# A recommender interaction kernel in fp32 split matmuls: four product tiles go through a PSUM bank, layer 2 runs per slab, loads follow their buffer's last reader

## The chip, the cores and the metric

One core of a Trainium2 chip. The metric is the device time of one execution in microseconds, from the first to the last instruction of the program with what lies around them. Before the change it was measured three times.

## What is computed

A compressed interaction network of three layers on x of shape (2048 samples, 32 fields, 32 dims). The last dimension d is carried along and summed at the end; every layer is a matmul over all pairs of rows:

```python
z = jnp.einsum('bhd,bmd,ohm->bod', h, x, W.reshape(O, H, F))
z = jax.nn.relu(z + b[None, :, None])
if i < n_layers - 1:
    half = O // 2
    h, direct = (z[:, :half, :], z[:, half:, :])
else:
    direct = z
```

The first two layers have 128 outputs, of which 64 go on as h and 64 straight to the result; the third has one. The output is (2048, 129): the sums over d of all direct parts. Inputs and result are fp32.

## The kernel before, in words

**Tiles.** The columns are (sample, dim), 2048 x 32 = 65536 of them, cut into NC = 128 chunks of C = 512; four chunks (BUFS) are a slab. The first slab and the last are written out, the 30 between them run in a loop, with a step of four chunks. Rotated copies of x hold row (r + t) mod 32 opposite each row of h, so that a product of h and a copy gives 32 pairs for each of four groups of rows: `xlo` holds copies 0 to 3 (one buffer per chunk of a slab), `xhi` copies 4 to 7 (two buffers). They come by DMA from a table `x_rows` in HBM, which holds x twice over with the fields as rows; SyncE writes it slab by slab from the input, in runs of 128 bytes.

**Layer 0.** ScalarE copies x of a chunk from `x4` (SBUF) to the PSUM bank `xps`; VectorE multiplies it with `xlo` into `prod0` (four tiles, L579); TensorE takes four plain fp32 matmuls (L367) and two more on `prod16r`, which holds the pairs at distance 16 for the whole slab, high half and low half (L370, L371). `prod16` is made once per slab by VectorE (`product16` L627, `low16` L633) with ScalarE's rounding in between (`round16` L493).

**Layer 1.** ScalarE writes relu(z0) into the PSUM banks `ha` (two of them, L476) and `hb` (one, L481, with the quarters swapped) and its direct half into `direct` (L486). VectorE multiplies the banks with `xlo` and `xhi` into sixteen tiles `prod1` of 128 x 512 (L590), in five units. Each product is split for TensorE: ScalarE casts it to fp32r (`prodh`, L465), and prod1 - prodh is the low part `prodl` (L213). GpSimd makes it for four units, two tiles (1024 columns) at a time, and VectorE for the third unit, all four tiles (2048 columns) at once. TensorE takes three passes for each tile (L378): high weights with high and with low product, low weights with the high product. `s_used` of a unit tells ScalarE that its `prodh` may be overwritten, `s_lo` tells VectorE that its `prod1` may be.

**Layer 2**, chunk by chunk: relu(z1) goes to `h2` (L503, two halves of 256 columns), two matmuls on 128 columns give u (L401), VectorE multiplies with `xq` (L603), one matmul sums over the rows (L407), ScalarE writes relu of four numbers per partition to `zlast` (L511). `reduce` (L607) sums the direct rows over d.

**Order.** Every engine has one queue in program order; the order is written out by hand. VectorE in a step: layer 0 of chunk c + 1, five products of c, the low part of the third unit, then layer 2 and the reduce of c - 2. TensorE is about a chunk behind and puts layer 0 of c + 2 between two units. ScalarE has the casts of c in the order of the products, the copy of x for c + 2, relu(z0) of c + 1, and relu(z1) of c - 1 last. SyncE's `load(c)` waits until ScalarE has copied x of chunk c - 1 (`s_xps`), then issues four loads of `xhi` for chunk c - 2, four of `xlo` and one of `x4` for c, and the two of `xq` for c - 4; the copy of the next slab goes ahead of the first chunk's loads (L224) and the pairs' loads behind the third's.

## Time and profile before

| | us |
|---|---|
| median of 3 runs | 2247.89 (2240.66 to 2249.98) |
| the profiled execution | 2247.25 |
| its span in the profile | 2245.4 |
| TensorE matmul, busy | 2073.1 (92%) |
| VectorE, busy | 2098.1 (93%) |
| GpSimd, busy | 2005.8 (89%) |
| ScalarE, busy | 1920.1 (86%) |
| DMA queue of SyncE | 69.0% of 16 engines, 345.07 MB |

Busy time counts an instruction from its start to its end, waits in the middle of it too; matmul ends are modelled, so that rows of matmuls overlap and their starts are what to go by. In rows of a timeline a number in square brackets is the idle time before the instruction and what ended it; "x4" merges four instructions and their duration is that of all. In the rows DVE is VectorE, ACT is ScalarE, PE is TensorE and POOL is GpSimd; `prod` stands for prod0, prod1 and prod16 alike, `x` for x4, `z` for z0 and z1. A row of busy time by stretch has the stretch, its length, the busy us of PE, PEld (weight loads), DVE, ACT and POOL, each with its number of instructions, the granted TensorE clock as a share of full speed, the DMA engines' busy share and GB/s.

### The profile page before, as it was taken

The numbers are of one execution on the slowest core, as the hardware profiler recorded it, in microseconds if no ns is written. First come the engines' busy times: TensorE is split into PE (matmuls) and PEld (weight loads), VectorE is DVE, ScalarE is ACT, GpSimd is POOL, SyncE is SP. The second block draws the span as 40 slices with busy tenths as digits, with TensorE's granted clock in tenths as the row PEclk, the third lists the DMA queues.
The fourth block names the chain that finished last, engine by engine and source line by source line (L and its number), as shares of the span: only waits on it lengthen the run. The fifth ranks groups of instructions, "written<-read, shape, count | busy, mean of one in ns | idle before, by whom it ended". The sixth has DMA issues, their size and how long they took to land.

```text
span 2245.4 us, 29995 instructions
## 1 busy us (share of the span) xinstructions
PE 2073.1 (92%) x8240; PEld 1454.1 (65%) x8240; DVE 2098.1 (93%) x1239; ACT 1920.1 (86%) x2602; POOL 2005.8 (89%) x780
## 2 busy tenths in 40 slices
PE   4899999999999999999999999999999999999997
PEld 2566666666666666666666766666666666666666
DVE  5889999999999999999999999999999999999996
ACT  3888898888998888998888988888989889988895
POOL 1889999889999899998999999999989899988997
PEclk8999999999999999999999999999999999999998
DMA  7677677667766776776776776776776677677661
GB/s 166 136 160 159 155 164 158 153 149 158 166 156 153 161 158 147 169 157 150 165 160 156 168 156 150 164 162 155 164 157 154 153 157 168 154 157 162 145 151 41
DMA packets 323502, 346.82 MB, mean 154 GB/s; under 512 B 150688, under 2 KB 167072, under 8 KB 323360
## 3 DMA queue, kind: packets, MB, share of 16 engines
q1 hardware_dynamic: 322608, 345.07, 69.0%
q10 hardware_dynamic: 880, 1.59, 0.2%
q8 instruction: 6, 0.10, 0.0%
q14 instruction: 8, 0.07, 0.0%
HBM read 345.52 MB, written 17.83 MB: 162 GB/s over the span
## 4 chain that ended last, share of the span: by engine, by line
SPq 31%; DMA 22%; ACT 15%; issue 14%; PE 11%; POOL 6%; DVE 1%; ACTq 0%; DVEq 0%; POOLq 0%
DMA x<-x_rows 17%; SPq L224 11%; ACT prodh L465 8%; SPq L268 8%; PE z L378 7%; SPq L250 6%; POOL prodl L213 6%; SPq L239 4%; DMA xhi<-x_rows 4%; PE z L367 3%; ACT ha L476 2%; ACT xps L437 2%; DMA x_rows<-in_r_x_dram 1%; ACT hb L481 1%; ACT direct L486 1%
## 5 line engine op out<-in xcount | busy, mean ns | idle before, releaser
L213 POOL TENSOR_TENSOR prodl<-prod,prodh 128x1024 fp32r<-128x1024 f32 x768 | 2004.6, 2647 | 222.0 <-ACT prodh L465 221.9
L465 ACT CAST prodh<-prod 128x1024 fp32r<-128x1024 f32 x1024 | 1022.3, 1047 | 116.7 <-DVE prod L590 72.3
L378 PE MATMUL z<-prodh,w1Th 128*128 128x512 f32 x2048 | 836.6, 409 | 17.0 <-POOL prodl L213 16.9
L378 PE MATMUL z<-prodl,w1Th 128*128 128x512 f32 x2048 | 805.7, 393 | 0.0
L378 PE MATMUL z<-prodh,w1Tl 128*128 128x512 f32 x2048 | 805.6, 393 | 0.0
L367 PE MATMUL z<-prod,w0T 128*128 128x512 f32 x1024 | 471.4, 604 | 46.9 <-ACT direct L486 45.5
L378 PEld LDWEIGHTS z<-prodh,w1Th 128*128 128x128 f32 x2048 | 388.0, 189 | 132.0 <-POOL prodl L213 31.6
L378 PEld LDWEIGHTS z<-prodh,w1Tl 128*128 128x128 f32 x2048 | 388.1, 189 | 86.1
L378 PEld LDWEIGHTS z<-prodl,w1Th 128*128 128x128 f32 x2048 | 389.1, 190 | 71.8
L213 DVE TENSOR_TENSOR prodl<-prod,prodh 128x2048 fp32r<-128x2048 f32 x128 | 417.8, 3264 | 3.1 <-ACT prodh L465 3.1
L590 DVE TENSOR_TENSOR prod<-ha,xhi 128x2048 f32<-128x2048 f32 x128 | 292.0, 2281 | 84.3 <-issue 83.5
L367 PEld LDWEIGHTS z<-prod,w0T 128*128 128x128 f32 x1024 | 196.2, 194 | 255.4 <-issue 227.6
L481 ACT ACTIVATE hb<-z,biases_and_qsel 32x512 f32<-32x512 f32 x512 | 329.8, 644 | 8.1
L590 DVE TENSOR_TENSOR prod<-hb,xhi 128x1024 f32<-128x1024 f32 x256 | 300.2, 1212 | 3.0 <-POOL prodl L213 3.0
L579 DVE TENSOR_TENSOR prod<-xps,xlo 128x2048 f32<-128x2048 f32 x128 | 291.6, 2278 | 11.8 <-ACT xps L437 11.8
L590 DVE TENSOR_TENSOR prod<-ha,xlo 128x2048 f32<-128x2048 f32 x128 | 291.6, 2278 | 0.9 <-ACT ha L476 0.9
L590 DVE TENSOR_TENSOR prod<-hb,xlo 128x2048 f32<-128x2048 f32 x128 | 291.6, 2278 | 0.0
L437 ACT COPY xps<-x 128x512 f32<-128x512 f32 x128 | 75.7, 591 | 140.9 <-DMA x<-x_rows 139.3
L476 ACT ACTIVATE ha<-z,biases_and_qsel 64x512 f32<-64x512 f32 x256 | 165.7, 647 | 1.7
L503 ACT ACTIVATE h<-z,biases_and_qsel 64x256 f32<-64x256 f32 x256 | 120.0, 469 | 13.4 <-PE z L378 8.6
L407 PE MATMUL uz<-biases_and_qsel,v 128*128 128x4 f32 x256 | 42.3, 236 | 79.9 <-DVE v L603 79.9
L407 PEld LDWEIGHTS uz<-biases_and_qsel,v 128*128 128x128 f32 x256 | 44.0, 190 | 109.7 <-DVE v L603 104.2
(53 smaller groups left out, 831.2 us busy)
## 6 DMA issues: line engine op xcount, KB each, us to landing
xlo<-x_rows SPq DMA_DIRECT2D x512, 256.0 KB
xhi<-x_rows SPq DMA_DIRECT2D x512, 256.0 KB, 4.7
x<-x_rows SPq DMA_DIRECT2D x128, 256.0 KB
x_rows<-in_r_x_dram SPq DMA_DIRECT2D x62, 256.0 KB, 10.4
xa<-x_rows SPq DMA_DIRECT2D x64, 128.0 KB
xb<-x_rows SPq DMA_DIRECT2D x64, 128.0 KB
xq<-x_rows SPq DMA_DIRECT2D x256, 32.0 KB
out_dram<-prod SPq DMA_DIRECT2D x1, 1032.0 KB, 4.6
```

The source lines that it names most:

```text
L213: return eng.tensor_tensor(prodl[:, part, :], prod1[:, part, :], prodh[:, part, :].bitcast(F32), ALU.subtract)
L224: sp.dma_start(slab_rows(i)[F * half:F * half + F], slab_in[i]).then_inc(s_slab, 16)
L250: sp.dma_start(xhi[Q * q:Q * q + Q, k, :, :], windows(xrows[4 * T0 + q:4 * T0 + q + F, bass.ds(c * C, C)])).then_inc(s_xhi[k], 16)
L268: sp.dma_start(xq[2 * Q * j:2 * Q * j + 2 * Q, k, :], cols[j]).then_inc(s_xq[k], 16)
L367: nc.tensor.matmul(z0[:, :], w0T[:, t, :], prod0[:, t, :], start=(t == 0), stop=False)
L378: mm = nc.tensor.matmul(z, w, p, start=first and t == FIRST[n] and m == 0, stop=last and t == FIRST[n + 1] - 1 and m == len(passes) - 1)
L437: nc.scalar.copy(xps[:, :], x4[:, :]).then_inc(s_xps, 1)
L465: nc.scalar.copy(prodh[:, part, :], prod1[:, part, :]).then_inc(s_hi[n], 1)
L476: last = nc.scalar.activation(h1[0][k % 2][H * half:H * half + H, :], z0[0:H, :], RELU, bias=b0s[0:H, :])
L481: last = nc.scalar.activation(h1[1][k % 2][Q * q:Q * q + Q, :], z0[s:s + Q, :], RELU, bias=b0s[s:s + Q, :])
L579: nc.vector.tensor_tensor(prod0[:, :, :], xps[:, :].unsqueeze(1).broadcast_to([P, T0, C]), xlo[:, k, :, :], ALU.mult).then_inc(s_p0, 1)
L590: nc.vector.tensor_tensor(prod1[:, tiles(n), :], h1[ab][k % 2][:, :].unsqueeze(1).broadcast_to([P, count, C]), rotated_x(k, t0, count), AL ...
```

## The change

**Four tiles through a bank.** The sixteen tiles are now eight units: P and R (four tiles each, with `xhi`), Q and S (two each, copies 2 and 3 of `xlo`), and A, B, C, D (one each, copies 0 and 1). P, Q, A, B use `ha`, the others `hb`. The products of A to D are written to a PSUM bank `dp`, which took the place of the second `ha`; ScalarE casts from it, and VectorE subtracts the cast from it. The bank is used four times per chunk, so each product waits for the subtract before it. GpSimd makes the low parts of P, Q, R and S, two tiles at a time, six instructions per chunk as before, and VectorE no longer makes that of a four tile unit. `product16` and `low16` move from VectorE to GpSimd, into the third chunk of a slab.

**Relu of layer 0.** The outputs are held in the other order, so that one activation writes all 128 rows to `direct`, and `ha` and `hb` are copies from there.

**Layer 2 per slab.** `h2` collects four chunks as two rows of 512 columns in two halves of the partitions; u is two matmuls of 512 columns, the product is 512 wide, the sum gives four rows (one per chunk) of 512 columns, relu and a reduction over d follow on these four partitions, and the 16 numbers per chunk go by a small DMA to a table in HBM, at the end from there to `z2c`, a row per chunk, and into the output tile.

**Loads.** Each load waits for the last reader of its buffer: `x4` of c + 3 for the copy of c + 2, `xhi` of c + 2 for R's product of c, `xlo` of c + 4 for D's product of c, `xq` once per slab for the slab's product. The slab copy is issued two slabs ahead. In the prologue the first `xhi` goes ahead of the pairs, and the first loads of `x4` go each ahead of their chunk's `xlo`, or behind it for the third.

Cut to its core (the weights' preparation, semaphores and the output's layout are left out):

```diff
+    FIRST = {"P": 0, "R": 4, "Q": 8, "S": 10, "A": 12, "B": 13, "C": 14, "D": 15}
+    COUNT = {"P": 4, "R": 4, "Q": 2, "S": 2, "A": 1, "B": 1, "C": 1, "D": 1}
+    TILE0 = {"P": 4, "R": 4, "Q": 2, "S": 2, "A": 0, "B": 1, "C": 0, "D": 1}
+    SIDE = {"P": 0, "R": 1, "Q": 0, "S": 1, "A": 0, "B": 0, "C": 1, "D": 1}
+    LOWS = {"P": 2, "R": 2, "Q": 1, "S": 1, "A": 1, "B": 1, "C": 1, "D": 1}
+    NPROD = 12
...
+        h1 = [ps("ha", [P, C]), ps("hb", [P, C])]
...
+        dp = ps("dp", [P, C])
...
+            def load_x4(c):
+                cols = xrows[0:F, bass.ds(c * C, C)]
+                sp.dma_start(x4[:, :], cols.unsqueeze(0).broadcast_to([4, F, C])).then_inc(s_x4, 16)
...
+            def store_z2(g):
+                sp.wait_ge(s_z2s, g + 1)
+                sp.dma_start(z2rows[bass.ds(BUFS * g, BUFS), :], z2s[0:BUFS, :]).then_inc(s_z2d, 16)
+            def step(i, k):
+                c = BUFS * i + k
+                if k == 0 and (not known(i) or i + 1 < NS):
+                    sp.wait_ge(s_slab, 32 * i + 64)
+                    if not known(i) or i + 2 < NS:
+                        copy_slab(i + 2)
+                if not known(c) or c + 3 < NC:
+                    sp.wait_ge(s_xps, c + 3)
+                    load_x4(c + 3)
+                if not known(c) or c + 2 < NC:
+                    sp.wait_ge(s_p1["R"], c + 1)
+                    load_hi(c + 2, k)
+                if not known(c) or c + BUFS < NC:
+                    sp.wait_ge(s_dp, 4 * c + 4)
+                    load_lo(c + BUFS, k)
+                if k == 0 and (not known(i) or i + 1 < NS):
+                    sp.wait_ge(s_p16, i + 1)
+                    load_pairs(i + 1)
+                if k == 2:
+                    if not known(i) or i >= 1:
+                        sp.wait_ge(s_v, i)
+                    load_xq(i)
+                if k == 3 and (not known(i) or i >= 1):
+                    store_z2(i - 1)
...
+            def product16(g):
+                pool.wait_ge(s_x16, 64 * (g + 1))
+                nc.gpsimd.tensor_tensor(prod16[:, :], xa[:, :], xb[:, :], ALU.mult).then_inc(s_p16, 1)
+            def low16(g):
+                pool.wait_ge(s_h16, g + 1)
+                half = slice(P // 2, P)
+                nc.gpsimd.tensor_tensor(prod16r[half, :], prod16[half, :], prod16r[half, :].bitcast(F32),
+                                        ALU.subtract).then_inc(s_l16, 1)
...
             def step(i, k):
                 c = BUFS * i + k
-                for n in MADE:
-                    if UNITS[n][3] == "pool":
-                        for j, part in enumerate(parts(n)):
-                            pool.wait_ge(s_hi[n], LOWS[n] * c + j + 1)
-                            low_half(nc.gpsimd, part).then_inc(s_lo[n], 1)
+                pairs = k == 2 and (not known(i) or i + 1 < NS)
+                if pairs:
+                    product16(i + 1)
+                low("P", 0, c)
+                low("Q", 0, c)
+                low("P", 1, c)
+                if pairs:
+                    pool.wait_ge(s_lo["P"], LOWS["P"] * c + 2)
+                    low16(i + 1)
+                    pool.wait_ge(s_l16, i + 2)
+                low("R", 0, c)
+                low("R", 1, c)
+                low("S", 0, c)
...
+            def layer2_u(g):
+                pe.wait_ge(s_h2, BUFS * g + BUFS)
+                if not known(g) or g >= 1:
+                    pe.wait_ge(s_z2, g)
+                for j in range(2):
+                    mm = nc.tensor.matmul(uz[H * j:H * j + H, :], w2s[:, :], h2[:, j, :], start=True, stop=True)
+                mm.then_inc(s_u, 1)
+            def layer2_sum(g):
+                pe.wait_ge(s_v, g + 1)
+                nc.tensor.matmul(uz[0:BUFS, :], qsel[:, :], v[:, :], start=True, stop=True).then_inc(s_zT, 1)
...
+            def step(i, k):
+                c = BUFS * i + k
+                later = not known(i) or i >= 1
                 if not known(c) or c >= 2:
...
+                unit("Q", c, k, first=True)
+                unit("C", c, k)
+                unit("B", c, k)
+                if k == 1 and later:
+                    layer2_sum(i - 1)
+                unit("A", c, k)
+                unit("P", c, k)
+                if not known(c) or c + 2 < NC:
+                    layer0(c + 2, (k + 2) % BUFS, i + (k + 2) // BUFS)
+                unit("R", c, k)
+                unit("S", c, k)
+                if k == 0 and later:
+                    layer2_u(i - 1)
+                unit("D", c, k, last=True)
...
+            def cast(n, j, c):
+                if j == 0:
+                    act.wait_ge(s_p1[n], c + 1)
+                    if not known(c) or c >= 1:
+                        act.wait_ge(s_used[n], c)
+                nc.scalar.copy(prodh[:, part(n, j), :], prod1[:, part(n, j), :]).then_inc(s_hi[n], 1)
+            def cast_dp(n, c):
+                act.wait_ge(s_dp, 4 * c + "ABCD".index(n) + 1)
+                if not known(c) or c >= 1:
+                    act.wait_ge(s_used[n], c)
+                nc.scalar.copy(prodh[:, FIRST[n], :], dp[:, :]).then_inc(s_dh, 1)
...
+            def out0(c, k):
+                act.wait_ge(s_z0, c + 1)
+                if not known(c) or c >= BUFS:
+                    act.wait_ge(s_sum, c - BUFS + 1)
+                nc.scalar.activation(direct[:, k, :], z0[:, :], RELU, bias=b0s[:, :]).then_inc(s_r0, 1)
+            def copy_ha(c, k):
+                act.wait_ge(s_r0, c + 1)
+                if not known(c) or c >= 1:
+                    act.wait_ge(s_dp, 4 * c - 2)
+                for half in range(2):
+                    last = nc.scalar.copy(h1[0][H * half:H * half + H, :], direct[H:O, k, :])
+                last.then_inc(s_ha, 1)
+            def copy_hb(c, k):
+                if not known(c) or c >= 1:
+                    act.wait_ge(s_dp, 4 * c)
+                for q in range(4):
+                    s = H + Q * ((q + 1) % 2)
+                    last = nc.scalar.copy(h1[1][Q * q:Q * q + Q, :], direct[s:s + Q, k, :])
+                last.then_inc(s_hb, 1)
...
+            def out1(c, k, g):
+                act.wait_ge(s_used["D"], c + 1)
+                if not known(g) or g >= 1:
+                    act.wait_ge(s_u, g)
+                z = z1[k % 2]
+                row = H * (k % 2)
+                nc.scalar.activation(h2[row:row + H, k // 2, :], z[0:H, :], RELU, bias=b1s[0:H, :]).then_inc(s_h2, 1)
+                nc.scalar.activation(direct[H:O, k, :], z[H:O, :], RELU, bias=b1s[H:O, :]).then_inc(s_z1r, 1)
+            def out2(g):
+                act.wait_ge(s_zT, g + 1)
+                nc.scalar.activation(z2, uz[0:BUFS, :], RELU, bias=b2s[0:BUFS, :]).then_inc(s_z2, 1)
+            def step(i, k):
+                c = BUFS * i + k
+                cast_dp("A", c)
+                if k == 2 and (not known(i) or i >= 1):
+                    out2(i - 1)
+                cast("P", 0, c)
+                cast("Q", 0, c)
+                cast_dp("B", c)
+                if not known(c) or c + 2 < NC:
+                    copy_x(c + 2)
+                if not known(c) or c + 1 < NC:
+                    out0(c + 1, (k + 1) % BUFS)
+                cast("P", 1, c)
+                if k == 2 and (not known(i) or i + 1 < NS):
+                    round16(i + 1)
+                cast_dp("C", c)
+                cast("R", 0, c)
+                cast("S", 0, c)
+                cast_dp("D", c)
+                if not known(c) or c + 1 < NC:
+                    copy_ha(c + 1, (k + 1) % BUFS)
+                cast("R", 1, c)
+                if not known(c) or c + 1 < NC:
+                    copy_hb(c + 1, (k + 1) % BUFS)
+                if not known(c) or c >= 1:
+                    out1(c - 1, (k - 1) % BUFS, i + (k - 1) // BUFS)
...
+            def mult(n, c, k):
                 if not known(c) or c >= 1:
-                    dve.wait_ge(s_zT, c)
-                nc.vector.tensor_tensor(v[:, :], u, xq[:, k % 2, :], ALU.mult).then_inc(s_v, 1)
+                    dve.wait_ge(s_lo[n], LOWS[n] * c)
+                nc.vector.tensor_tensor(prod1[:, tiles(n), :],
+                                        h1[SIDE[n]][:, :].unsqueeze(1).broadcast_to([P, COUNT[n], C]),
+                                        x_of(n, k), ALU.mult).then_inc(s_p1[n], 1)
+            def mult_dp(n, c, k):
+                if n != "A":
+                    dve.wait_ge(s_lo["ABCD"["ABCD".index(n) - 1]], c + 1)
+                elif not known(c) or c >= 1:
+                    dve.wait_ge(s_lo["D"], c)
+                nc.vector.tensor_tensor(dp[:, :], h1[SIDE[n]][:, :], xlo[:, k, TILE0[n], :],
+                                        ALU.mult).then_inc(s_dp, 1)
+            def low_dp(n, c):
+                dve.wait_ge(s_dh, 4 * c + "ABCD".index(n) + 1)
+                nc.vector.tensor_tensor(prodl[:, FIRST[n], :], dp[:, :], prodh[:, FIRST[n], :].bitcast(F32),
+                                        ALU.subtract).then_inc(s_lo[n], 1)
+            def layer2(g):
+                dve.wait_ge(s_u, g + 1)
+                dve.wait_ge(s_xq, 16 * g + 16)
+                nc.vector.tensor_tensor(v[:, :], uz[:, :], xq[:, :], ALU.mult).then_inc(s_v, 1)
+            def reduce2(g):
+                dve.wait_ge(s_z2, g + 1)
+                if not known(g) or g >= 1:
+                    dve.wait_ge(s_z2d, 16 * g)
+                nc.vector.tensor_reduce(z2s[0:BUFS, :], z2.rearrange("k (b d) -> k b d", d=D), AX_X,
+                                        ALU.add).then_inc(s_z2s, 1)
             def reduce(c, k):
...
             def step(i, k):
                 c = BUFS * i + k
-                more = k == BUFS - 2 and (not known(c) or c + BUFS < NC)
+                later = not known(i) or i >= 1
                 if not known(c) or c + 1 < NC:
                     layer0(c + 1, (k + 1) % BUFS, i + (k + 1) // BUFS)
-                if more:
-                    product16(i + 1)
-                layer1(c, k, i)
-                if more:
-                    low16(i + 1)
+                dve.wait_ge(s_ha, c + 1)
+                mult_dp("A", c, k)
+                dve.wait_ge(s_xhi[k % 2], 64 * (BUFS // 2 * i + k // 2 + 1))
+                mult("P", c, k)
+                mult("Q", c, k)
+                low_dp("A", c)
+                mult_dp("B", c, k)
+                dve.wait_ge(s_hb, c + 1)
+                mult("R", c, k)
+                if k == 2 and later:
+                    reduce2(i - 1)
+                low_dp("B", c)
+                mult_dp("C", c, k)
+                mult("S", c, k)
+                low_dp("C", c)
+                mult_dp("D", c, k)
+                if k == 1 and later:
+                    layer2(i - 1)
                 if not known(c) or c >= 2:
-                    layer2(c - 2, (k - 2) % BUFS, i + (k - 2) // BUFS)
                     reduce(c - 2, (k - 2) % BUFS)
...
+                low_dp("D", c)
```

## Rows read from the trace of the kernel before

**Rows 1.** Busy time by stretch, one slab in the middle.

```profile
1069.70:1137.70 68.00, 63.25 (x256) 44.18 (x255) 64.64 (x37) 59.33 (x81) 62.73 (x26) 1.00 0.70 157
```

**Rows 2.** Waits over the whole span: total us, times, longest; last the queue of SyncE.

```profile
ACT xps L437 <- DMA x<-x_rows: 139.3, 63, 7.9
...
DVE prod L590 <- issue: 83.5, 31, 5.1
...
SPq L250 <- ACT xps L437: 661.1, 94, 11.8
```

**Rows 3.** Timeline of VectorE, one chunk: start us, duration us.

```profile
1001.45 2.28 DVE L579 TENSOR_TENSOR prod<-xps,xlo 128x2048 f32<-128x2048 f32 x1
...
1010.24 2.34 DVE L590 TENSOR_TENSOR prod<-hb,xhi 128x1024 f32<-128x1024 f32 x2
1012.50 4.43 DVE L213 TENSOR_TENSOR prodl<-prod,prodh 128x2048 fp32r<-128x2048 f32 x1
1016.86 0.28 DVE L603 TENSOR_TENSOR v<-uz,xq 128x128 f32<-128x128 f32 x1
1017.06 0.67 DVE L607 TENSOR_REDUCE sums<-direct 128x512 f32 x1
1017.65 2.27 DVE L579 TENSOR_TENSOR prod<-xps,xlo 128x2048 f32<-128x2048 f32 x1
```

**Rows 4.** Timeline of VectorE: its once-per-slab product in slabs 1 and 31.

```profile
76.67 0.99 DVE L627 TENSOR_TENSOR prod<-xa,xb 128x512 f32<-128x512 f32 x1 [1.98 <-DMA xb<-x_rows]
...
2123.39 2.22 DVE L627 TENSOR_TENSOR prod<-xa,xb 128x512 f32<-128x512 f32 x1
```

**Rows 5.** By line: duration ns min/median/max, first and last start; last a GpSimd timeline row.

```profile
L213 DVE TENSOR_TENSOR prodl<-prod,prodh x127: 2278/3154/9131, 69.2 to 2215.2; 128x2048 fp32r<-128x2048 f32 x127
...
L213 POOL TENSOR_TENSOR prodl<-prod,prodh x765: 2346/2409/4502, 58.9 to 2226.4; 128x1024 fp32r<-128x1024 f32 x192
...
L627 DVE TENSOR_TENSOR prod<-xa,xb x32: 693/2233/2415, 31.9 to 2123.4; 128x512 f32<-128x512 f32 x32
...
L633 DVE TENSOR_TENSOR prod16r<-prod,prod16r x32: 689/2742/2775, 33.3 to 2138.2; 64x512 fp32r<-64x512 f32 x32
...
1002.95 4.75 POOL L213 TENSOR_TENSOR prodl<-prod,prodh 128x1024 fp32r<-128x1024 f32 x2
```

**Rows 6.** Timeline of TensorE, from layer 0 to layer 0.

```profile
1005.49 3.59 PE L367 MATMUL z<-prod,w0T 128*128 128x512 f32 x8
...
1009.38 0.39 PE L378 MATMUL z<-prodh,w1Th 128*128 128x512 f32 x1
...
1013.24 0.39 PE L378 MATMUL z<-prodh,w1Tl 128*128 128x512 f32 x1
1013.56 0.44 PE L401 MATMUL uz<-h,w2s 128*64 128x128 f32 x4
1013.93 0.50 PE L378 MATMUL z<-prodh,w1Th 128*128 128x512 f32 x1
...
1021.11 3.59 PE L367 MATMUL z<-prod,w0T 128*128 128x512 f32 x8
```

**Rows 7.** Timeline of ScalarE, in a middle chunk and while the weights are made.

```profile
12.55 0.59 ACT L454 CAST w16h<-z 128x512 fp32r<-128x512 f32 x1 [0.27 <-PE z L347]
...
1009.21 2.00 ACT L465 CAST prodh<-prod 128x1024 fp32r<-128x1024 f32 x2
1011.23 0.59 ACT L437 COPY xps<-x 128x512 f32<-128x512 f32 x1
...
1015.59 2.62 ACT L481 ACTIVATE hb<-z,biases_and_qsel 32x512 f32<-32x512 f32 x4
```

**Rows 8.** Timeline of the queue of SyncE: a slab copy.

```profile
1024.34 8.82 SPq L224 DMA_DIRECT2D x_rows<-in_r_x_dram  x2
```

**Rows 9.** Timeline of ScalarE: the first step's copy, and the last relu of layer 1.

```profile
41.15 0.59 ACT L437 COPY xps<-x 128x512 f32<-128x512 f32 x1 [7.88 <-DMA x<-x_rows]
...
2231.13 0.95 ACT L503 ACTIVATE h<-z,biases_and_qsel 64x256 f32<-64x256 f32 x2 [8.63 <-PE z L378]
```

More of the change, by code:

```diff
@@ L265, in load_xq @@
[L265 to L277 removed]
+            def load_xq(g):
+                cols = xrows[0:F, bass.ds(g * BUFS * C, BUFS * C)].rearrange("f (k n) -> k f n", n=C)
+                sp.dma_start(xq[:, :], cols).then_inc(s_xq, 16)
@@ L289, in _ @@
[L289 to L301 removed]
+            load_lo(2, 2)
@@ new lines, in _ @@
+            sp.wait_ge(s_xps, 2)
+            load_x4(2)
+            load_lo(3, 3)
+            for k in range(BUFS):
+                step(0, k)
+            with sp.Fori(1, NS - 2) as i:
+                for k in range(BUFS):
+                    step(i, k)
+            for i in (NS - 2, NS - 1):
+                for k in range(BUFS):
+                    step(i, k)
+            last = BUFS * (NS - 1)
+            sp.wait_ge(s_z2d, 16 * (NS - 1))
+            sp.dma_start(z2c[0:last, :], z2rows[0:last, :]).then_inc(s_z2c, 16)
```

368 lines of the change are left out of this document (118 added, 250 removed).

## The prediction, made before the changed kernel was run

> **What bounds the kernel now.** First read the table by stretches for one slab (four chunks) in the middle [rows 1]: in 68.0 us TensorE is busy 63.25, VectorE 64.64, GpSimd 62.73 and ScalarE 59.33, at a granted TensorE clock of 1.00, the 2.4 GHz level. No engine has 10% to spare except ScalarE, so the question is which of them sets the pace and what a chunk costs each. The period comes from the instruction that VectorE runs once per slab [rows 4]: (2123.39 - 76.67) / 30 = 68.22 us, or **17.06 us a chunk**; 128 x 17.06 = 2183.6, so 61.8 us of the 2245.4 us span lie before and behind the steady part.
>
> Then read VectorE's timeline [rows 3]. From one layer-0 product to the next are 16.20 us without any idle time: 2048 wide products start (1010.24 - 1001.45) / 4 = 2.20 us apart, the two 1024 wide ones take 2.26, and the subtract of one unit's low part took 4.43. Its source line [rows 5] shows why that stands out: minimum 2278 ns, median 3154. GpSimd's subtracts, which also read two SBUF operands, have a median of 2409 and a maximum of 4502, and start 2.36 us apart where VectorE only multiplies [rows 5]. The two 512 wide instructions for layer 0's pairs go the same way: 693 and 689 ns alone, 2233 and 2742 in the median. VectorE's multiplies have one operand in PSUM and keep their 2.28 us beside a busy GpSimd. So two instructions that each read two SBUF operands hold each other up. VectorE's bill is 4 x 2.20 + 2.26 + 3.15 + 0.79 (v and the reduce) + (2.23 + 2.74) / 4 = 16.24 us a chunk. The other 0.8 us are waits for loads [rows 2]: ScalarE 139.3 us for x, VectorE 83.5 us before the product with xhi ("issue" here: its only open condition is the load of xhi). SyncE itself waited 661.1 us for ScalarE's copy into xps with the loads of xhi, four chunks' large loads then go out in one bunch, and a slab copy held the queue for 8.82 us [rows 8].
>
> **Part by part.** *Low parts.* GpSimd keeps six subtracts of 1024 a chunk. Removed from VectorE are the 2048 wide subtract with its two SBUF operands and the pair work. What is left there reads PSUM and one SBUF operand at most, so GpSimd is priced by the spacing 2.36: 14.2 us. It gains product16 and low16 per slab, which the trace does not show on GpSimd: half of 2.41 is 1.2 each, with three waits for its own results; 2.7 / 4 = 0.68. At a full 2.41 each it would be 1.25. GpSimd: **14.9**, at most 15.4.
> The Trainium skill (SBUF — State Buffer, Who interferes with whom) states that a VectorE instruction with at most one SBUF input, outside the two-port modes, does not contend with GpSimd. By that rule GpSimd falls to the same 14.2; the trace agrees as far as the multiplies show it.
>
> *VectorE.* Two 2048 products and layer 0's: 3 x 2.20 = 6.60; two 1024: 2.26; four multiplies and four subtracts of 512 with the bank dp; reduce 0.59; layer 2's 512 wide product and reduction once per slab, 1.2 / 4 = 0.30. A 512 wide one lasts 0.69 alone [rows 5]; back to back 0.08 are overlapped as in 2.28 against 2.20 (0.61), while behind a wait for its own result or a cast they are not (0.75). No row has VectorE writing to PSUM; I take 0.68, 8 x 0.68 = 5.44. VectorE: **15.2**, between 14.6 and 15.8 (8 x 0.61, 8 x 0.75).
>
> *ScalarE.* Six casts of 1024, 1.00 each [rows 7]: 6.0. Four from dp at 0.59 (the row of w16h) plus 0.03: 2.45. Copy of x 0.57. out0 and the two of out1 at 0.66 (four hb activations in 2.62): 2.0. Six copies from SBUF into ha and hb at 0.57, as the copy into xps: 3.4, at most 6 x 0.66 = 3.9. Per slab two of 0.6: 0.3. ScalarE: **14.7**, at most 15.3.
>
> *TensorE* [rows 6]. 17 passes from 1009.38 to 1013.24 are 0.227 each; 48 x 0.227 = 10.90. Layer 0 takes 1009.38 - 1005.49 = 3.89, so eight records of 512 columns take (3.89 - 0.45) / 8 = 0.43. The chunk shown took 1021.11 - 1005.49 = 15.62, of which layer 2 was 0.83, 0.37 of it in four records of 128 columns. Afterwards a slab has four records of 512 for u and two for the sum, 6 x 0.43 = 2.58, and about 0.4 at the switches: 3.0 / 4 = 0.75. Layer 2 thus costs what it did, since columns count and not calls. TensorE: **15.54**. Nothing in the change touches this; it is the next bound.
>
> *The ring of VectorE and ScalarE.* Each of A to D passes multiply, cast, subtract through the one bank. From A's cast on (0), VectorE: low A, B to 1.4; R 3.6; low B, C 5.0; S 6.2; low C, D 7.6; reduce 8.2; low D waits for D's cast. ScalarE: P0, Q0, B, x, out0, P1 to 4.9; C 5.1 to 5.7; R0, S0 7.7; D 8.3. Then VectorE: low D 9.0, layer 0 11.2, A 11.9, P and Q 15.2; ScalarE: ha, R1, hb, out1 14.1, A's cast 14.7. The ring closes at 15.2, plus 0.3 in the second chunk of a slab (layer 2's product) and 0.6 in the third (reduce2, out2, round16): 15.45 on average. The casts lie beside R, S and the reduction; with that cover gone each costs 0.59 and two handovers on VectorE.
>
> *Queues.* GpSimd's extra 2.7 us stand ahead of P's and R's low parts in the third chunk; it has 4 x (15.5 - 14.2) = 5.2 us per slab to give them back. out2 and round16 stand ahead of the casts of P and C. TensorE's u (1.7 us) stands ahead of D, its sum ahead of A. On SyncE, x goes first, one chunk ahead of its copy; xhi goes after R's product, some 23 us before P needs it; xlo after D's product, two chunks ahead. Seen from its queue, the 8.82 us of a slab copy stand ahead of one x load only. The 0.8 us of load waits go to nothing. The share of the DMA engines rises from 0.70 [rows 1] to 0.70 x 17.06 / 15.7 = 0.76.
>
> *Start and end.* The first xhi (1 MB) is now sent ahead of the pairs, and the second chunk's xlo behind its x, where the first step waited for x until 41.15 [rows 9]. At the 157 GB/s of [rows 1] 1 MB is 6 us, partly beside the weights: +4, between 0 and 10. At the end [rows 9] 14.3 us follow the last h2. The last slab's u, v, sum and activation are 1.3 + 0.4 + 0.7 + 0.3 longer, and a reduction (0.7) and a transfer (3 to 5) come in, while transposes and bank copies leave the chain (about 6): +1.5, between -1 and 4.
>
> **The sum.** The longest bill is TensorE's 15.54; the ring's 15.45 is so near it, and the longer chunks lie so differently (the slab's first for TensorE, the third for the other two), that with one buffer per unit, some 2 us of play, I add 0.15: **15.7**. 128 x 15.7 = 2009.6; + 61.8 + 4 + 1.5 = 2077 span; + 1.9 that the profiled run's 2247.25 has outside its span = **2079**. That run is 0.6 from the median 2247.89, so it stands for the median.
>
> **Rivals.**
> (1) *Ring-bound.* The small instructions cost more: VectorE's at 0.8, its write to PSUM included, give 6.60 + 2.26 + 6.4 + 0.9 = 16.2; 128 x 16.2 + 69 (the 67.3 outside the steady part and the 1.9) = 2143 (2107 to 2175). For it: eight instructions replace one, and 2.28 and 1.21 for twice and once 1024 leave 0.14 fixed in each. Against: 0.69 is measured for two of 512. Chance 0.23.
> The Trainium skill (VectorE: DVE Perf Modes, The TRN2 errata) states a fixed cost per instruction, which speaks against cutting a subtract into small ones. By the 691 ns that it measured at 512, without overlap, VectorE's bill would be an estimated 15.3.
> (2) *Slower.* ScalarE comes late to the one bank at C and D, where only S (1.13) and the reduction (0.6) cover a cast and what is queued ahead of it (R0, S0). From 1.8 us of idle time a chunk, 0.45 per round trip, the gain is gone: (2245.4 - 67.3) / 128 = 17.0 against 15.2. If VectorE waits one cast of 1024 at each of C and D, 17.2, and the time is 128 x 17.2 + 69 = 2271. Against: by the ring above ScalarE is there within 0.1. Chance 0.06.
> (3) *Loads still late.* The change does not do what it says, the 0.8 stays: 16.5, 2181. Against: each load now has over a chunk. Chance 0.06.
> (4) *GpSimd stays slow.* With the 62.73 / 4 = 15.7 of [rows 1] plus 0.68, 16.4: 2168. Chance 0.05.
> The forecast itself, TensorE-bound with up to 0.35 of coupling (2053 to 2107), has 0.60.
>
> **How the numbers follow.** The low end is TensorE's bill alone with the cheapest start and end, 1989 + 62 - 1, less a few us for the start: 2045. The high end takes in most of rival 1: 2160. Outside are part of rivals 1, 3 and 4 and all of 2. A measurement here can tell about 0.5% from no change. Faster than that are the forecast and rivals 1, 3 and 4, 0.94, less 0.01 for two of them together: 0.93. Of rival 2, 0.05 is slower and 0.01 within 0.5%, which makes 0.02 there.
>
> **What would show it.** Right: per chunk 15.6 to 15.8 us, TensorE busy over 96% of a middle stretch; GpSimd's 1024 subtracts with a maximum near 2.45 us; no ScalarE wait for x after the first slab; VectorE's 512 wide ones at 0.69. Wrong: VectorE idle before the subtracts from dp (rival 2), waits for xlo or xhi (3), GpSimd without idle time (4), or a 512 wide instruction at 0.75 or more (1). If VectorE and ScalarE have idle time and TensorE too, the play of 2 us was the step that failed.

## The result, and the profile after

The changed kernel takes **2276.82 us** in the median (2273.03 to 2283.27, 4 runs) against 2248.20 for the kernel before in the same session: a ratio of 1.0137, 95% interval 1.0104 to 1.017. It is slower by 1.4%, where 2079 (2045 to 2160) was forecast. Its profiled run has a span of 2271.2 us.

The busy times, from the page of the changed kernel:

```profile
span 2271.2 us, 29793 instructions
PE 2076.3 (91%) x7656; PEld 1443.0 (64%) x7656; DVE 1932.3 (85%) x1879; ACT 1852.7 (82%) x2634; POOL 1900.1 (84%) x844
q1 hardware_dynamic: 309936, 345.08, 74.9%
```

VectorE, ScalarE and GpSimd all have less to do than before (by 166, 67 and 106 us), and the span grew. The time went into waiting. The waits over the whole span, first those of the engines, then those of SyncE's queue; they answer to [rows 2]:

```profile
DVE prodl L622 <- ACT prodh L464: 263.3, 153, 8.6
POOL prod L311 <- DMA xb<-x_rows: 243.3, 32, 39.8
ACT xps L451 <- DMA x<-x_rows: 239.5, 64, 9.1
...
SPq L210 <- ACT xps L451: 441.4, 73, 8.6
```

ScalarE waits 239.5 us for x where it waited 139.3, and GpSimd, which did not wait for a load before, waits 243.3 us for xb at product16, now the head of its third step. VectorE's 263.3 us before a subtract from dp follow from both: ahead of C's cast, which such a subtract needs, ScalarE has the copy of x and, in the third step, `round16`, which needs product16.

Where the compute side stands is seen in VectorE's timeline in two undisturbed chunks and GpSimd's around the third:

```profile
999.86 2.28 DVE L602 TENSOR_TENSOR prod<-xps,xlo 128x2048 f32<-128x2048 f32 x1
...
1006.70 0.70 DVE L617 TENSOR_TENSOR dp<-ha,xlo 128x512 f32<-128x512 f32 x1
...
1009.50 0.68 DVE L622 TENSOR_TENSOR prodl<-dp,prodh 128x512 fp32r<-128x512 f32 x1
...
1014.71 2.29 DVE L602 TENSOR_TENSOR prod<-xps,xlo 128x2048 f32<-128x2048 f32 x1
...
1029.78 2.28 DVE L602 TENSOR_TENSOR prod<-xps,xlo 128x2048 f32<-128x2048 f32 x1
```

```profile
165.30 1.30 POOL L311 TENSOR_TENSOR prod<-xa,xb 128x512 f32<-128x512 f32 x1 [3.69 <-DMA xb<-x_rows]
...
1060.61 1.26 POOL L311 TENSOR_TENSOR prod<-xa,xb 128x512 f32<-128x512 f32 x1 [8.92 <-DMA xb<-x_rows]
...
2098.55 1.26 POOL L311 TENSOR_TENSOR prod<-xa,xb 128x512 f32<-128x512 f32 x1 [8.42 <-DMA xb<-x_rows]
```

Two chunks take 14.85 and 15.07 us, VectorE's own bill of 15.2 or a little under it; the once-per-slab product gives (2098.55 - 165.30) / 28 = 69.04 us a slab, 17.26 a chunk, against 17.06 [rows 4]. Four chunks of 15.1 are 60.4; the stop of about 8.6 us in the third chunk makes up the rest. TensorE, whose bill for four chunks is 62.2, is busy 59.69 of the 60 us up to 1060 and then idle for 6.50.

SyncE's timeline in the slab around it shows what the late loads stand behind (duration is the time of sending):

```profile
1014.30 4.18 SPq L214 DMA_DIRECT2D xlo<-x_rows  x4
1018.69 1.01 SPq L235 DMA_DIRECT2D z_rows<-z2s  x1
1020.50 9.05 SPq L202 DMA_DIRECT2D x_rows<-in_r_x_dram  x2
1029.83 1.04 SPq L210 DMA_DIRECT2D x<-x_rows  x1
1031.16 2.05 SPq L219 DMA_DIRECT2D xhi<-x_rows  x4
1033.51 1.81 SPq L214 DMA_DIRECT2D xlo<-x_rows  x4
1035.59 1.28 SPq L227 DMA_DIRECT2D xa<-x_rows  x2
1037.07 2.23 SPq L227 DMA_DIRECT2D xb<-x_rows  x2
1039.41 0.55 SPq L210 DMA_DIRECT2D x<-x_rows  x1
```

The same stretch in pieces of 5 us (columns as in [rows 1]: stretch, length, busy us of PE, PEld, DVE, ACT, POOL, granted clock, DMA share, GB/s):

```profile
1020.00:1025.00 5.00, 5.00 (x19) 3.28 (x18) 4.97 (x5) 4.01 (x7) 4.77 (x3) 1.00 0.71 153
1025.00:1030.00 5.00, 5.00 (x23) 4.05 (x22) 4.57 (x8) 4.96 (x8) 5.00 (x3) 1.00 0.24 73
...
1035.00:1040.00 5.00, 5.00 (x19) 3.24 (x18) 4.96 (x5) 4.49 (x8) 4.24 (x3) 1.00 1.07 183
...
1055.00:1060.00 5.00, 5.00 (x22) 3.77 (x21) 2.94 (x4) 0.00 (x0) 0.00 (x0) 1.00 1.02 151
1060.00:1065.00 5.00, 0.12 (x1) 0.00 (x0) 0.00 (x0) 1.91 (x3) 4.39 (x3) 1.00 0.26 82
1065.00:1070.00 5.00, 3.38 (x8) 2.73 (x9) 3.33 (x5) 4.94 (x9) 4.92 (x3) 0.51 0.97 213
```

While the copy is sent the DMA engines fall to a share of 0.24. Then 3 MB go out in one bunch: x, xhi, xlo, the pairs, and the next x, which was sent at 1039.41, was wanted at 1054.3 and landed at 1063. ScalarE stands from 1054.3, VectorE from 1058.0 and TensorE from 1060, and TensorE, after 6.50 idle us, came back at 0.51, its 1.2 GHz level.

A share of a quarter is no mark of the copy. From 500 us on, 43 of 180 single microseconds have a share between 0.2 and 0.3, and it also comes where no copy is being sent: above from 1060 to 1065, and here in the first experiment below, whose copy has long runs:

```profile
1031.00:1035.00 4.00, 4.00 (x13) 2.12 (x12) 3.96 (x5) 3.65 (x6) 3.94 (x3) 1.00 0.26 92
```

It is about what four of the 16 engines can do, and the landings tell which loads these are. The trace keeps each step by which a transfer raises its semaphore. A load of xhi or xlo has 16 steps. One of x, xa, xb or xq has five: one soon after it is sent and four as its data land. In this slab the four of xa end at 1051.07 and 1054.28 (its two halves), those of xb at 1057.44 and 1060.54, those of x at 1063.07, one after the other. Of the four loads of xhi that were sent behind this x, 12 of 16 steps each were there by 1054.80, and the last four of each only from 1063.56 to 1067.35. Read together, x and the pairs all go through the same four engines, behind those engines' part of everything else, and the other twelve have nothing left at 1061.

### The profile page after: what moved, and what is told of

Read it like the earlier page. It is cut to its first block, busy times and chain, and to the rows that moved or that the text cites. A ratio compares the mean times of both kernels' runs of the same rounds, so it can differ in the third digit from the quotient of the medians.

```text
span 2271.2 us, 29793 instructions
## 1 busy us (share of the span) xinstructions
PE 2076.3 (91%) x7656; PEld 1443.0 (64%) x7656; DVE 1932.3 (85%) x1879; ACT 1852.7 (82%) x2634; POOL 1900.1 (84%) x844
## 2 busy tenths in 40 slices
DMA packets 310862, 346.84 MB, mean 153 GB/s; under 512 B 150720, under 2 KB 150720, under 8 KB 310592
## 4 chain that ended last, share of the span: by engine, by line
POOL 63%; issue 25%; PE 5%; DMA 2%; SPq 2%; ACT 1%; POOLq 0%; DVE 0%; DVEq 0%; ACTq 0%
POOL prodl L321 61%; PE z L396 4%; POOL prod16r L316 2%; SPq L202 1%; PE z L384 1%; DMA xb<-x_rows 1%; DMA x_rows<-in_r_x_dram 1%; DMA x<-x_rows 1%; SPq L214 1%; SPq L219 0%; ACT prodh L458 0%; POOLq L320 0%; POOL prod L311 0%; SPq L227 0%; ACT hb L485 0%
## 5 line engine op out<-in xcount | busy, mean ns | idle before, releaser
L321 POOL TENSOR_TENSOR prodl<-prod,prodh 128x1024 fp32r<-128x1024 f32 x768 | 1818.1, 2403 | 108.6 <-ACT prodh L458 104.1
L458 ACT CAST prodh<-prod 128x1024 fp32r<-128x1024 f32 x768 | 784.9, 1045 | 44.5 <-PE z L396 37.3
L622 DVE TENSOR_TENSOR prodl<-dp,prodh 128x512 fp32r<-128x512 f32 x512 | 350.2, 684 | 264.8 <-ACT prodh L464 263.3
L396 PEld LDWEIGHTS z<-prodh,w1Tl 128*128 128x128 f32 x2048 | 396.6, 194 | 96.1
L464 ACT CAST prodh<-dp 128x512 fp32r<-128x512 f32 x512 | 298.7, 583 | 48.6 <-PE z L396 23.5
L485 ACT COPY hb<-direct 32x512 f32<-32x512 f32 x512 | 297.4, 581 | 7.7
L608 DVE TENSOR_TENSOR prod<-hb,xhi 128x2048 f32<-128x2048 f32 x128 | 291.9, 2281 | 0.0
L451 ACT COPY xps<-x 128x512 f32<-128x512 f32 x128 | 75.6, 591 | 241.4 <-DMA x<-x_rows 239.5
L311 POOL TENSOR_TENSOR prod<-xa,xb 128x512 f32<-128x512 f32 x32 | 41.0, 1280 | 243.3 <-DMA xb<-x_rows 243.3
L617 DVE TENSOR_TENSOR dp<-hb,xlo 128x512 f32<-128x512 f32 x256 | 179.1, 699 | 8.8
L617 DVE TENSOR_TENSOR dp<-ha,xlo 128x512 f32<-128x512 f32 x256 | 177.9, 695 | 4.9 <-ACT ha L477 0.5
L608 DVE TENSOR_TENSOR prod<-ha,xlo 128x1024 f32<-128x1024 f32 x128 | 155.6, 1216 | 0.0
L608 DVE TENSOR_TENSOR prod<-hb,xlo 128x1024 f32<-128x1024 f32 x128 | 155.5, 1214 | 0.0
## 6 DMA issues: line engine op xcount, KB each, us to landing
x_rows<-in_r_x_dram SPq DMA_DIRECT2D x62, 256.0 KB, 11.2
```

Of the source, the lines that this page charges most:

```text
L321: nc.gpsimd.tensor_tensor(prodl[:, part(n, j), :], prod1[:, part(n, j), :], prodh[:, part(n, j), :].bitcast(F32), ALU.subtract).then_inc(s ...
L396: mm = nc.tensor.matmul(z, w, p, start=first and t == FIRST[n] and m == 0, stop=last and t == FIRST[n] + COUNT[n] - 1 and m == len(passes) ...
L451: nc.scalar.copy(xps[:, :], x4[:, :]).then_inc(s_xps, 1)
L458: nc.scalar.copy(prodh[:, part(n, j), :], prod1[:, part(n, j), :]).then_inc(s_hi[n], 1)
L464: nc.scalar.copy(prodh[:, FIRST[n], :], dp[:, :]).then_inc(s_dh, 1)
L485: last = nc.scalar.copy(h1[1][Q * q:Q * q + Q, :], direct[s:s + Q, k, :])
```

## The experiments

Three theories. **A:** the slab copy, in its place and with its 128-byte runs, makes x and the pairs late. **B:** the pairs are late on their own account, at a reader that now stands at the head of GpSimd's step. **C:** the rings of the engines set the pace and load waits only fill slack. Ratios are against the kernel before, in the same session.

**The runs of the slab copy.** Same bytes, but in long runs (x is then in a wrong order in the table):

```diff
-                    sp.dma_start(slab_rows(i)[F * half:F * half + F], slab_in[i]).then_inc(s_slab, 16)
+                    sp.dma_start(xrows[F * half:F * half + F, bass.ds(i * BUFS * C, BUFS * C)],
+                                 slab_flat[i]).then_inc(s_slab, 16)
```

> The slab copy moves the same bytes into the same rows, but as runs of 8 KB in place of 128 bytes, so that the table holds x in a wrong order; nothing else changes. Theory A (the slab copy is the cause: SyncE is held 9.05 us while it sends 128-byte runs and the engines fill up slowly, then 5 MB of loads go out in one bunch): the waits for x (239.5 us) and for xb (243.3 us) nearly vanish and the time falls to 2060 to 2100 us. Theory B (the pairs' load, whose reader now stands at the head of the third step on GpSimd, is late on its own): the time stays within 1% of 2277. Theory C (the rings of the engines set the pace, the waits for loads only show their slack): within 1% of 2277 too, and the waits move to other operands.

Measured: **2084.37 us**, ratio 0.928 (0.925 to 0.932). The waits for x fell to 46.8 us and those for xb to 65.7, of which 38.3 are the prologue's. Its middle stretch of 207 us:

```profile
1000.00:1207.00 207.00, 206.67 (x785) 144.46 (x784) 197.60 (x192) 190.68 (x272) 195.43 (x86) 1.00 0.79 171
```

TensorE is busy throughout. A holds, C falls: that is the forecast's time, to 5 us, and also its pace: from the pairs' product at 154.87 to that at 1973.51 are 29 slabs, 15.68 us a chunk. The DMA engines move 171 GB/s in this stretch, where the changed kernel has a mean of 153, so the throughput was there.

**The pairs early; x early; both.**

```diff
-                if k == 0 and (not known(i) or i + 1 < NS):
-                    sp.wait_ge(s_p16, i + 1)
-                    load_pairs(i + 1)
+                if k == 3 and (not known(i) or i + 2 < NS):
+                    sp.wait_ge(s_slab, 32 * i + 96)
+                    sp.wait_ge(s_p16, i + 2)
+                    load_pairs(i + 2)
```

> The pairs' loads of slab i + 2 are sent at the end of the fourth step of slab i, a step before the slab copy and some 60 us before product16 reads them. Theory B: GpSimd's 243.3 us of waiting for xb go and the time falls to 2060 to 2120. Theory A: the wait for xb goes, but the one for x stays at 150 to 240 us, since x4 of the third step is late in the same bunch (half a MB less is ahead of it): 2200 to 2270. Theory C: no change of over 0.5%.

```diff
-        x4 = sb("x4", [P, C])
+        x4 = sb("x4", [P, 2, C])
...
-                if not known(c) or c + 3 < NC:
+                if not known(c) or c + 4 < NC:
                     sp.wait_ge(s_xps, c + 3)
-                    load_x4(c + 3)
+                    load_x4(c + 4, k)
```

> x4 gets a second buffer and is sent one chunk earlier, so its load has some 15 us more; the pairs stay where they are. Theory A with the bunch reaching x first: ScalarE's 239.5 us of waiting for x go, GpSimd's 243.3 us for xb stay and hold up the chunk all the same: 2230 to 2280. If x alone were the cause: 2060 to 2120. Theory C: no change of over 0.5%.

> Both: the pairs early and two buffers of x4. Theories A and B agree here that both late operands are then in time: the waits for x and xb fall under 40 us together, 15.6 to 15.9 us a chunk, 2065 to 2110 us, if no third load (xlo, xhi) comes late. Theory C: no change of over 0.5% from 2277, with the waits on other operands.

Measured: pairs early 2249.07 us, ratio 1.003 (1.001 to 1.006), xb at 43.1 us (the prologue), x at 286.7. x early 2267.61, ratio 1.012 (1.007 to 1.016), x at 13.5 us in 3 waits, xb at 233.6. Both 2200.84, ratio 0.981 (0.977 to 0.985). So x and xb are late for the same reason at the same time, and taking one away leaves the other. With both gone the next load is late, as the waits of the kernel with both show:

```profile
DVE prod L613 <- DMA xhi<-x_rows: 165.1, 36, 8.1
ACT prodh L463 <- DVE prod L613: 121.6, 31, 7.0
```

B falls: the pairs alone were worth 28 us of the 190. My expectation for both (2065 to 2110) was missed; that the bunch itself had not moved would explain it.

**The copy in four pieces**, one at the end of each step; then with two buffers of x4 as well. The wait for the slab moves too, behind the first step's loads of x and xhi in the first kernel and to the head of the step in the second.

```diff
-                        copy_slab(i + 2)
...
+                if not known(i) or i + 2 < NS:
+                    copy_piece(i + 2, k)
```

> The changed kernel with the slab copy cut into four pieces of 16 samples, one sent at the end of each step, in place of two transfers of 64 samples ahead of the first step's loads. Same bytes, same 128-byte runs, same place of every other load. Theory A1 (it is the bunch: the 9 us in which SyncE sends nothing else, and what piles up behind): the waits for x and xb fall under 100 us together, 2085 to 2130 us. Theory A2 (the 128-byte runs simply take engine time that is missing, wherever they are sent): the waits spread over the four steps, 2200 to 2270.

> As e5_pieces, with two buffers of x4 sent a chunk earlier. If the four pieces still leave x late by a little in some steps, this takes it away: 2070 to 2100 us by A1; by A2 it gains what e3_x_two gained, 5 to 15 us, and stays above 2180.

Measured: 2151.90 us, ratio 0.956 (0.953 to 0.959), and with x early **2335.59**, ratio 1.035 (1.032 to 1.038), the slowest of all. In the first, the same bytes in the same short runs cost 125 us less, by being spread and sent behind each step's loads. x is still late (183.4 us), and the time lies between the ranges of A1 (2085 to 2130) and A2 (2200 to 2270), in neither. The second was expected to gain and lost 184 us. Its wait for the slab has to stand ahead of the first step's x, and there it waits for the piece sent just before:

```profile
SPq L242 <- DMA x_rows<-in_r_x_dram: 124.6, 29, 7.5
...
POOL prod L317 <- DMA xb<-x_rows: 290.5, 32, 37.9
DVE prod L614 <- DMA xhi<-x_rows: 169.9, 87, 3.6
```

Loads that were due stood behind a wait for one that had just left. In the first kernel the wait for the slab, behind x and xhi, took 19.0 us. I read it as the same fault again, made by a wait; this wait was not moved by itself.

**Without the large loads**, for both kernels. The loads of xlo and xhi bring 64 of 512 columns after the first chunks:

```diff
+                    w = C if known(c) and c < BUFS else 64
-                    sp.dma_start(xlo[Q * q:Q * q + Q, k, :, :],
-                                 windows(xrows[q:q + F, bass.ds(c * C, C)])).then_inc(s_xlo[k], 16)
+                    sp.dma_start(xlo[Q * q:Q * q + Q, k, :, 0:w],
+                                 windows(xrows[q:q + F, bass.ds(c * C, w)])).then_inc(s_xlo[k], 16)
```

> The changed kernel with the loads of xlo and xhi cut to 64 of 512 columns after the first chunks (the rest of the buffers keeps old data); the slab copy stays as it is. It tells the held queue from the busy engines. If SyncE's 9 us of sending is enough to make x and xb late: waits stay above 100 us each. If it is the collision of the copy with the large loads: no wait for a load is left and the time is the engines' own, 15.5 to 15.7 us a chunk, 2050 to 2085 us. A time above 2150 would mean that the bills of the compute engines were wrong.

> The kernel before with the loads of xlo and xhi cut to 64 of 512 columns after the first chunks, as e6_thin is for the changed one. Its difference from e6_thin (2082 us) is what the compute side of the change is worth. By the prediction's bill (VectorE 16.24 us a chunk) it would take 2079 + 64 = 2143 us. e8_before_long_runs stayed at 2238 with fewer load waits and a longer mean of VectorE's subtract (3.50 against 3.26 us): if the hold-up of the two-SBUF-operand instructions grows as the load waits go, this one stays at 2200 to 2240 too, and the mean of that subtract rises over 3.5 us.

Measured: the changed kernel **2082.12 us**, ratio 0.924 (0.922 to 0.926), waits for loads only in the prologue; the kernel before **2215.19**, ratio 0.988 (0.983 to 0.992). In the first, the copy of both halves was sent in 1.90 us and a half landed in 4.1 (median), against 9.05 and 11.2 beside the large loads. It takes the collision, not the copy by itself. The second shows that the kernel before hardly depended on its loads: with them gone, its two-operand instructions held each other up more. From that kernel, the lines of VectorE's and GpSimd's subtracts (mean ns after the busy us), and GpSimd in one stretch:

```profile
L213 DVE TENSOR_TENSOR prodl<-prod,prodh 128x2048 fp32r<-128x2048 f32 x128 | 441.2, 3447 | 9.1 <-ACT prodh L467 8.8
L213 POOL TENSOR_TENSOR prodl<-prod,prodh 128x1024 fp32r<-128x1024 f32 x768 | 2083.1, 2756 | 100.0 <-ACT prodh L467 100.0
998.68 72.73 POOL L213 TENSOR_TENSOR prodl<-prod,prodh 128x1024 fp32r<-128x1024 f32 x27
```

27 subtracts in 72.73 us are 2.69 us each without a gap: GpSimd is never idle there, at 6 x 2.69 = 16.2 us a chunk, where unhindered it takes 2.36.

**The kernel before with long runs.** The same edit as the first, on the other kernel.

> The kernel before with the slab copy in runs of 8 KB, as in e1_long_runs (wrong order in the table). By the bills, what is left is VectorE's 16.24 us a chunk with its two-SBUF-operand instructions: 128 x 16.3 + 64 = 2150 us (2130 to 2180), and against e1_long_runs (2084) that is the worth of the compute side of the change. If the kernel before lost nothing to its slab copy, it stays at 2244.

Measured: 2237.99 us, ratio 0.993 (0.990 to 0.995). Its waits for x fell from 139.3 to 96.1 us and those for xhi from 83.5 to 40.5, 86 us less in all, and the profiled executions of the two kernels took the same time (2247). VectorE's subtracts took 30 us more together (447.7 against 417.8), their median rose from 3.14 to 3.90 us, and one took 10.15; ScalarE's waits for a product rose by 42 us. I had expected 2150. The load waits of [rows 2] were slack there.

**Half of the short runs.** The upper 32 rows of the table are the same as the lower, and are copied from them in long runs:

```diff
-                        copy_slab(i + 2)
+                        copy_first(i + 2, 0, BUFS * CB)
...
+                if k == 1 and (not known(i) or i + 2 < NS):
+                    sp.wait_ge(s_half, 16 * i + 16)
+                    copy_second(i + 2)
```

> The changed kernel, but only the first 32 rows of a slab's table are copied from the input in 128-byte runs; the second 32, which are the same, are copied from the first in 8 KB runs at the end of the next step. The 128-byte packets halve (150720 to about 87000), the bytes stay. If the cause is what 128-byte runs take of the engines: the waits for x and xb halve and the time lies between e1_long_runs and the changed kernel, 2150 to 2200 us. If a copy of any size in that place is enough: 2250 to 2280.

Measured: 2258.03 us, ratio 1.005 (1.003 to 1.007); packets under 512 bytes fell from 150720 to 89280, the waits stayed (x 231.8, xb 227.9). The range for short runs that cost by their amount, 2150 to 2200, was missed: with half of the copy's short runs gone the kernel gains 19 us, with all of them gone 192. One transfer of 256 KB is sent in 0.71 us, and the x behind it is then held:

```profile
1014.59 0.71 SPq L267 DMA_DIRECT2D x_rows<-in_r_x_dram  x1
1019.25 4.73 SPq L211 DMA_DIRECT2D x<-x_rows  x1
```

**Another queue.** The slab copy goes out through ScalarE's DMA queue instead:

```diff
+                if k == 0 and (not known(i) or i + 2 < NS):
+                    act.wait_ge(s_slab, 32 * i + 64)
+                    for half in range(2):
+                        act.dma_start(slab_rows(i + 2)[F * half:F * half + F], slab_in[i + 2]).then_inc(s_slab, 16)
```

> The changed kernel with the slab copy sent by ScalarE at the head of the first step, through its own DMA queue; it waits for the slab before, which has long landed after the first slab. Same bytes, runs and loads. ScalarE pays two issues, 1 to 1.5 us a slab if its queue is not held. Theory Q (order: x, xhi, xlo and the pairs stand behind the copy in SyncE's rings, which move at the pace of the slowest of them): x and xb no longer wait, 2090 to 2140 us. Theory E (the engines themselves are slowed by 128-byte runs, whatever the queue): within 1% of 2277, and ScalarE may be held for some us a slab.

Measured: 2241.88 us, ratio 0.995 (0.993 to 0.997), in neither theory's range. Its waits speak for Q, its time shows the price:

```profile
ACT prodh L462 <- issue: 158.5, 30, 14.4
...
POOL prod L309 <- DMA xb<-x_rows: 71.8, 26, 37.5
ACT xps L449 <- DMA x<-x_rows: 44.3, 28, 3.5
...
1007.76 6.79 ACTq L510 DMA_DIRECT2D x_rows<-in_r_x_dram  x1
1014.73 0.59 ACT L462 CAST prodh<-dp 128x512 fp32r<-128x512 f32 x1 [5.23 <-issue]
```

x and xb are nearly in time (37.5 of the 71.8 are the prologue). Sending the second half now holds ScalarE for 6.79 us, and 158.5 us of its time go there instead. That also gives the loads more time, so the waits alone prove little. From being sent to its last step the second step's x takes a median of 17.5 us here against 22.2 in the changed kernel, the four loads of the pairs together 22.9 against 24.2: taking the copy out of SyncE's queue helps x by 5 us and the pairs hardly. Q holds in part.

**Everything together, with the right result.** The lower rows in two pieces at the ends of steps 1 and 2, the upper from them at the end of step 3, slab wait and pairs at the end of step 4, two buffers of x4:

```diff
+                    if k < 2:
+                        copy_first(i + 2, 2 * CB * k, 2 * CB * k + 2 * CB)
+                    if k == 2:
+                        sp.wait_ge(s_half, 32 * i + 32)
+                        copy_second(i + 2)
+                    if k == 3:
+                        sp.wait_ge(s_slab, 16 * i + 80)
+                        sp.wait_ge(s_p16, i + 2)
+                        load_pairs(i + 2)
```

> Everything together, with the right result: the first half of the rows in two pieces at the ends of steps 1 and 2, the second half from it at the end of step 3, the pairs right behind the slab at the end of step 4, and two buffers of x4. No wait for the slab stands at the head of SyncE's queue in front of loads that are due, unlike e9_pieces_x. If lateness of x, xb and the slab is all that keeps the changed kernel from its engines' own time (e6_thin: 2082): 2080 to 2110 us. If xhi or xlo come late in turn, as in e4_pairs_x: 2120 to 2160.

Measured: **2086.98 us** (2084.29 to 2089.13), ratio 0.9285 (0.9253 to 0.9316), 8% below the changed kernel. The larger waits for a load are the prologue's (12.1 us for xhi, in five, is the most that comes beside them), while the DMA share is the highest of all:

```profile
POOL prod L328 <- DMA xb<-x_rows: 38.3, 2, 37.9
DVE prod L619 <- DMA xlo<-x_rows: 24.2, 2, 19.8
...
q1 hardware_dynamic: 249936, 345.08, 79.3%
```

**The pairs back on VectorE**, in the kernel just shown: product16 and low16 as before the change.

```diff
-                nc.gpsimd.tensor_tensor(prod16[:, :], xa[:, :], xb[:, :], ALU.mult).then_inc(s_p16, 1)
+                nc.vector.tensor_tensor(prod16[:, :], xa[:, :], xb[:, :], ALU.mult).then_inc(s_p16, 1)
```

> e11_all (2087 us) with product16 and low16 back on VectorE, once per slab, as in the kernel before: the only two instructions there with two SBUF operands beside a busy GpSimd. By their medians in the trace of before, 2.23 and 2.74 us, VectorE gets 1.24 us a chunk: a bill of 15.2 + 1.2 = 16.4 and 2087 + 128 x 0.9 = 2200 us if it adds to the ring in full. If they take no longer than alone (0.69), 0.35 us a chunk: 2087 to 2110. GpSimd's maximum rises over 3 us in the first case.

Measured: 2147.36 us, ratio 0.9525 (0.949 to 0.956), so 60 us more than without. The product takes a median of 2310 ns there, the low part 2171, against 1.28 us on GpSimd and 0.69 on a VectorE left alone:

```profile
L628 DVE TENSOR_TENSOR prod<-xa,xb x32: 693/2310/2467, 41.4 to 2032.0; 128x512 f32<-128x512 f32 x32
...
L633 DVE TENSOR_TENSOR prod16r<-prod,prod16r x32: 690/2171/2704, 42.8 to 2046.2; 64x512 fp32r<-64x512 f32 x32
```

The bill with them is 15.2 + (2.31 + 2.17) / 4 = 16.3 us a chunk, and (2147 - 69) / 128 = 16.2 was measured: the bill was right, my sum of 2200 beside it was not, because it added to TensorE's pace a load that ran beside it. GpSimd's mean is 2424 ns, hardly more than free, and its maximum 2.86 us, where I had expected over 3.

## Why the prediction was wrong

**The step that failed** is in *Queues*: "Seen from its queue, the 8.82 us of a slab copy stand ahead of one x load only. The 0.8 us of load waits go to nothing." It counted the loads that are issued behind the copy in the same step, and gave every load the distance in time from its issue to its reader. What counts is everything that the load's own DMA engines still have to do when it is sent, and x and the pairs have only four. x of the next chunk is issued as soon as its buffer is free and needed one chunk (15 us) later. The second step's x, with the copy, 2 MB of xlo and xhi and the pairs in front, took a median of 22.2 us from being sent to its last step; with the pairs out of the way (second experiment) 14.7, with long runs in the copy (first) 16.7, without the large loads 5.9. In place of "nothing" the trace has 239.5 us for x and as much for xb, largely at the same time, 239.5 / 128 = 1.9 us a chunk, and the chunk took 17.26 in place of 15.7. Rival 3, loads still late, named the mechanism but took today's 0.8 as its price (2181, chance 0.06). A faster compute side sharpens it: four steps' loads in 60 us leave the queue less time to recover from the same copy. Of the 180 us from 500 on, taken one by one, the kernel before has 23 with a DMA share under 0.2, the changed one 1: by this its four loaded engines have next to no pause.

**What held.** With the copy out of the way (2084), with the large loads gone (2082) and with the order mended (2087) the kernel takes the time of the forecast within 8 us. TensorE's bill of 15.54 was the bound: the middle of the first experiment has it busy 206.67 of 207 us. VectorE's 512 wide instructions took 0.68 to 0.70 us, so the write to PSUM cost nothing extra; GpSimd's pair instructions 1.28 where 1.2 was taken; its subtracts have a maximum of 2495 ns in the mended kernel, where the rows before had 4502. ScalarE's copies from SBUF took 0.58. Rival 1 (dear small instructions) and rival 2 (the single bank) fell: the bank's four round trips fit into 14.85 us. The Trainium skill (SBUF — State Buffer, Who interferes with whom) states that a VectorE instruction with at most one SBUF input, outside the two-port modes, does not contend with GpSimd, and that one with two does, where the GpSimd instruction reads SBUF. The traces agree: GpSimd's maximum of 2495 ns in the mended kernel bears out the first, the 2310 ns of VectorE's product in the last experiment the second.

**What was also wrong, and did not show.** The kernel before was read as VectorE's 16.24 plus 0.8 of load waits. The runs without its loads (2215, where that reading gives 2143) and with long runs (2238) show that the waits were slack and that the hold-up of the two engines grew where they went. The change's compute side is therefore worth 2215 - 2082 = 133 us, more than I had put down to it; but the large loads cost the changed kernel 2277 - 2082 = 195 us and the one before only 2248 - 2215 = 33.

**Left open.** Why sending the copy holds SyncE. While it is held, the last steps of the xlo loads sent before it come in (1025.51 to 1029.76), and it is free again at 1029.55, so it seems to wait for the four loaded engines; that is my reading of one slab. No run spread x and the pairs over all 16 engines, so what this would be worth, with the copy left as it is, is not known.

## What to carry to other kernels

When a change makes the compute side faster, lay out the DMA queue in time as carefully as the engines: for each load, the bytes and transfers ahead of it when it is sent, against the time to its reader, not against the mean share of the DMA engines, which was 0.75 here while loads were 9 us late. Look at the share in pieces of a microsecond too: here a plateau at a quarter told that four engines had work left and the others none. Keep rarely sent, slowly moving transfers out of the front of loads with a short deadline, in pieces, and put a wait for such a transfer behind the loads that are due, never ahead of them. A wait that a profile shows on a kernel with several balanced engines may be slack: only taking it away tells what it is worth.

## What the runs showed of the hardware that I had not expected

- The time that an engine needs to send a DMA depends on what its queue still holds: 9.05 us for two transfers on SyncE, 6.79 us for one on ScalarE, 1.90 us for the same two when the DMA engines were idle. The price moves with the copy to whichever engine issues it.
- A VectorE instruction with two SBUF operands can be held for longer than one GpSimd instruction: the 2048 wide subtract took 2.28 us at least, 3.14 in the median, 9.13 at worst, and 10.15 in the kernel before with long runs. The excess of 7.9 us is an estimated three GpSimd subtracts of 2.41.
- A transfer does not always use all DMA engines: those of x, xa, xb and xq (their sources have an outermost dimension of four) landed in four steps, those of xlo and xhi in 16. In the slab shown the first kind landed one behind the other, from 1060 on with nothing left for the other engines (share 0.26).
